# Top-64 masks moved to GpSimd, selection rounds reordered and expert weights loaded earlier in a two-layer language-model tower

### Which function is being tuned?

```python
def _L1_ffn_ref(x, input_patterns, process_input_weights, process_values, output_input_weights, output_patterns):
    K_INPUT, K_PROCESS, K_OUTPUT = (64, 128, 64)
    input_acts = _gelu(jnp.einsum('bsd,nd->bsn', x, input_patterns))          # 512 wide
    top_in_acts, top_in_idx = jax.lax.top_k(input_acts, K_INPUT)
    input_repr = jnp.zeros((B, S, n_in), dtype=x.dtype).at[bi, si, top_in_idx].set(top_in_acts)
    process_acts = _gelu(jnp.einsum('bsn,pn->bsp', input_repr, process_input_weights))   # 256 wide
    top_p_acts, top_p_idx = jax.lax.top_k(process_acts, K_PROCESS)
    sel_values = process_values[top_p_idx]
    p_weights = jax.nn.softmax(top_p_acts, axis=-1)
    agg_value = jnp.einsum('bsk,bskd->bsd', p_weights, sel_values)
    output_acts = _gelu(jnp.einsum('bsd,od->bso', agg_value, output_input_weights))      # 512 wide
    top_o_acts, top_o_idx = jax.lax.top_k(output_acts, K_OUTPUT)
    sel_patterns = output_patterns[top_o_idx]
    return jnp.einsum('bsk,bskm->bsm', top_o_acts, sel_patterns)
```

### Which lines change?

GpSimd gets a helper `pick`. For the two 512-wide selections (i = 0 and 2) it turns the work tile into a mask and multiplies it by the activations in place, for two tiles at a time; TensorE then transposes the work tile itself. The work and best tiles are four instead of two, the tile `chosen` is gone, and the first overwriting of a work tile waits until TensorE has turned its earlier content. The 256-wide selection keeps its mask on VectorE, also in place. GpSimd's program places the four picks of a group between its other duties, and fetches the rows of the next group inside the present one. On VectorE more of a step's selection rounds come ahead of the attention's work in the steps SC < s < SC + 6 and OUT + 1. The experts' weights, which GpSimd's queue loaded in the mix stage, are loaded in the first attention, and their tiles are allocated before it. Some semaphores are merged or renamed.

```diff
@@ first attention, GpSimd @@
+            keep["w_loads"] = 3
+            for name in ("w1", "w2", "b1"):
+                src = {"w1": d["w1b"][:, 0:2, 0:FF], "w2": d["w2"], "b1": d["w1b"][:, 0:2, FF:FF + 4]}[name]
+                pool.dma_start(keep[name][:], src).then_inc(keep["w_in"], 16)
@@ mix stage, GpSimd @@
-            for name in ("w1", "w2", "b1"):
-                src = {"w1": d["w1b"][:, 0:2, 0:FF], "w2": d["w2"], "b1": d["w1b"][:, 0:2, FF:FF + 4]}[name]
-                pool.dma_start(keep[name][:], src).then_inc(keep["w_in"], 16)
@@ tower @@
-        work = sb("work", [P, 2, N_IN])
-        best = sb("best", [P, 2, 8])
+        work = sb("work", [P, QT, N_IN])
+        best = sb("best", [P, QT, 8])
-        chosen = sb("chosen", [P, 2, N_IN])
@@ tower, GpSimd @@
-            def send(j, pair):
+            def send(j, pair, f):
...
                 for t in range(QT):
+                    if t == 2 and f is not None:
+                        pick(f, 0, 0)
                     for c in range(TOP):
                         nc.gpsimd.indirect_dma_start(
...
+            def pick(f, i, pair):
+
+                rounds = (R_IN, None, R_OUT)[i]
+                tiles = (2 * pair, 2 * pair + 1)
+                at = f * (4 * QT) + i * QT + 4 * pair
+                for b, t in enumerate(tiles):
+                    wait_apart(pool, cst, sm["cleared"],
+                               f * ND + (QT * (R_IN + R_PR) if i else 0) + 2 * (pair + 1) * rounds - 1 + b)
+                    nc.gpsimd.tensor_scalar(work[:, t, :], work[:, t, :], IS_GONE, None, ALU.is_lt).then_inc(sm["picked"], 1)
+                for b, t in enumerate(tiles):
+                    wait_apart(pool, cst, sm["picked"], at + b + 1)
+                    nc.gpsimd.tensor_tensor(work[:, t, :], work[:, t, :], (acts, None, oacts)[i][:, t, :],
+                                            ALU.mult).then_inc(sm["picked"], 1)
...
-            def one_group(j, pair, more):
-                fetch(j, pair)
+            def one_group(j, pair, pair_of_next, more, last=False):
...
+                f = j - 1 if not isinstance(j, int) or j else None
                 if more:
-                    send(j + 4, pair + 2)
+                    send(j + 4, pair + 2, f)
+                elif f is not None:
+                    pick(f, 0, 0)
                 wait_apart(pool, cst, sm["a_var2"], j + 1)
...
+                if f is not None:
+                    pick(f, 0, 1)
                 wait_apart(pool, cst, sm["f_var"], j + 1)
...
+                if f is not None:
+                    pick(f, 2, 0)
+                if not last:
+                    fetch(j + 1, pair_of_next)
+                if f is not None:
+                    pick(f, 2, 1)
@@ tower, TensorE @@
-                pe.wait_ge(sm["chosen_done"], ONE + f * (3 * QT) + n + 1)
+                if i == 1:
+                    pe.wait_ge(sm["pr_chosen"], ONE + f * QT + t + 1)
+                else:
+                    pe.wait_ge(sm["picked"], ONE + f * (4 * QT) + i * QT + 4 * (t // 2) + 3 + t % 2)
...
-                    last = tr(x2[:, col(c)], chosen[:, t % 2, col(c)], ident[:, :])
+                    last = tr(x2[:, col(c)], work[:, t, col(c)], ident[:, :])
@@ tower, VectorE, choose @@
+                    if r == 0 and (i or not isinstance(f, int) or f):
+
+                        wait_apart(v, cst, sm["f_ct"], f * (3 * QT) + (i - 1) * QT + t + 1)
                     wait_apart(v, cst, sm["found"], at + 1 + b)
-                    nc.vector.match_replace(work[:, b, 0:width], best[:, b, :], src[b], GONE).then_inc(sm["cleared"], 1)
-                if r < rounds - 1:
+                    nc.vector.match_replace(work[:, t, 0:width], best[:, t, :], src[b], GONE).then_inc(sm["cleared"], 1)
+                if r < rounds - 1 or i != 1:
                     return
...
-                    else:
-                        stt(out=ch, in0=wk, scalar=IS_GONE, in1=(acts, None, oacts)[i][:, t, :], op0=ALU.is_lt,
-                            op1=ALU.mult).then_inc(sm["chosen_done"], 1)
@@ tower, VectorE, one_pass @@
+                    first = 2 if SC < s < SC + 6 else 1
                     if f is not None:
-                        for i, n in todo[:1]:
+                        for i, n in todo[:first]:
                             choose(f, i, n)
...
-                    early = 3 if SC < s < SC + 6 else 1
+                    early = len(todo) if SC < s < SC + 6 or s == OUT + 1 else 1
                     if f is not None:
-                        for i, n in todo[1:early]:
+                        for i, n in todo[first:early]:
                             choose(f, i, n)
```

More of the change, by code:

```diff
@@ L246, in tokens_phase, with attention0_phase @@
     return sems + gathered
-def attention0_phase(nc, d, cst, scr):
+def attention0_phase(nc, d, cst, scr, keep):
     H, DK, NR = 8, 64, 2 * P - 1
@@ L713, in mix_phase @@
         WL = HG - 2
-        keep["w_loads"] = 3
         def before(n):
@@ L1129, in tower_phase @@
             a_rz a_on a_silu2 a_ot a_otc a_y h2_done f_stats f_var f_pool f_rstd f_norm f_t f_xt f_act f_acted found
-            cleared chosen_done f_ct f_ctc f_pr f_practed f_exp f_rz f_agg f_aggc f_oact f_oacted f_out f_res
-            out_done t_turned x_turned y_out ct_in xd_in idx_sent idx_got merged matched wk_done""".split()
+            cleared picked pr_chosen f_ct f_ctc f_pr f_practed f_exp f_rz f_agg f_aggc f_oact f_oacted f_out f_res
+            out_done t_turned x_turned y_out ct_in xd_in idx_sent idx_got merged wk_step""".split()
         sm = {n: sem(n) for n in names}
@@ L1278, in fetch @@
                     wait_apart(pool, cst, y_stored[i], (pair + 1) * (16 * 2 * (BS // RING)))
-                pool.wait_ge(sm["wk_done"], ONE + TOP)
+                pool.wait_ge(sm["wk_step"], ONE + 3 * TOP)
                 for t in range(QT):
@@ L1329, in one_group @@
                 nc.gpsimd.tensor_scalar(sh, sh, -1.0, None, ALU.mult).then_inc(sm["f_rstd"], 1)
-            for j in range(4):
-                send(j, j // 2)
-            with pool.Fori(0, G // 2 - 2) as pair:
+                if f is not None:
[4 more added lines that the diff above has]
+                    pick(f, 2, 1)
+            for j in range(4):
+                send(j, j // 2, None)
+            fetch(0, 0)
+            for j in range(2):
+                one_group(j, 0, (j + 1) // 2, True)
+            with pool.Fori(1, G // 2 - 2) as pair:
                 for i in range(2):
-                    one_group(pair * 2 + i, pair, True)
+                    one_group(pair * 2 + i, pair, pair + i, True)
             for j in range(G - 4, G):
-                one_group(j, j // 2, False)
+                one_group(j, j // 2, (j + 1) // 2, False, j == G - 1)
+            for i in (0, 2):
+                for pair in range(2):
+                    pick(G - 1, i, pair)
         @block.tensor
@@ L1761, in attention @@
                         if not isinstance(a, int) or a >= 1:
-                            act.wait_ge(sm["chosen_done"], ONE + (a - 1) * (3 * QT) + QT)
+                            act.wait_ge(sm["picked"], ONE + (a - 1) * (4 * QT) + 2 * QT)
                         nc.scalar.activation(acts[:, t, :], (x1, x0)[t % 2][:, :], ACT.Gelu).then_inc(sm["f_acted"], 1)
@@ L1800, in patterns @@
                     if t >= 2:
-                        act.wait_ge(sm["chosen_done"], ONE + f * (3 * QT) + QT + t - 1)
+                        act.wait_ge(sm["pr_chosen"], ONE + f * QT + t - 1)
                     nc.scalar.activation(pexp[:, t % 2, :], pacts[:, t, :], ACT.Exp, bias=ptop[:, t:t + 1]).then_inc(sm["f_exp"], 1)
@@ L1953, in choose @@
                 at = f * ND + QT * sum((R_IN, R_PR, R_OUT)[:i]) + 2 * n
-                src = [(acts, pacts, oacts)[i][:, t, :] if r == 0 else work[:, t % 2, 0:width] for t in tiles]
+                src = [(acts, pacts, oacts)[i][:, t, :] if r == 0 else work[:, t, 0:width] for t in tiles]
                 for b, t in enumerate(tiles):
@@ L1959, in choose @@
                         wait_apart(v, cst, sm["cleared"], at - 1 + b)
-                    nc.vector.max(best[:, b, :], src[b]).then_inc(sm["found"], 1)
+                    nc.vector.max(best[:, t, :], src[b]).then_inc(sm["found"], 1)
                 for b, t in enumerate(tiles):
@@ L1963, in choose @@
                         v.wait_ge(sm["found"], ONE + at + 1 + b)
-                        ts(ptop[:, t:t + 1], best[:, b, 0:1], -1.0, None, ALU.mult)
+                        ts(ptop[:, t:t + 1], best[:, t, 0:1], -1.0, None, ALU.mult)
+                    if r == 0 and (i or not isinstance(f, int) or f):
+                        wait_apart(v, cst, sm["f_ct"], f * (3 * QT) + (i - 1) * QT + t + 1)
                     wait_apart(v, cst, sm["found"], at + 1 + b)
-                    nc.vector.match_replace(work[:, b, 0:width], best[:, b, :], src[b], GONE).then_inc(sm["cleared"], 1)
-                if r < rounds - 1:
```

(33 more changed lines are left out.)

### What did one profiled run look like?

One profiled execution on the slowest core, in us unless ns is written; L12 is line 12 of the kernel. 1 busy time (PEld: TensorE's weight loads), 2 busy tenths in 40 slices (PEclk: granted clock), 3 DMA queues, 4 the chain that ended last, 5 costly groups with the idle time before them and its releaser, 6 DMA issues. The chain is left out here.

```text
span 4134.9 us, 77351 instructions
## 1 busy us (share of the span) xinstructions
PE 3130.3 (76%) x19594; PEld 2582.8 (62%) x19595; DVE 3157.2 (76%) x9366; ACT 1896.5 (46%) x5622; POOL 844.0 (20%) x1110
## 2 busy tenths in 40 slices
PE   1299999865397887887979788797887978767543
PEld 0178878764386676766767667676676767655422
DVE  5387787635101689989898898988989889899999
ACT  2274474322255454554544545455454545533311
POOL 7311010010612302213121230312303012021000
PEclk9999999977697978879788797877879788675555
DMA  2524223372452322213222232222313222100000
GB/s 88 175 71 141 94 94 134 112 256 87 137 159 74 96 57 81 79 55 96 62 75 65 70 92 54 81 64 73 86 50 87 58 67 75 42 20 11 3 3 3
DMA packets 247603, 333.80 MB, mean 81 GB/s; under 512 B 29227, under 2 KB 138047, under 8 KB 244799
## 3 DMA queue, kind: packets, MB, share of 16 engines
q1 hardware_dynamic: 222927, 264.97, 22.2%
q0 software_dynamic: 19264, 55.62, 4.3%
q10 hardware_dynamic: 5040, 8.98, 0.6%
HBM read 249.17 MB, written 92.87 MB: 83 GB/s over the span
## 5 line engine op out<-in xcount | busy, mean ns | idle before, releaser
L1966 DVE MATCH_REPLACE8 tow_work<-tow_best,tow_work 128x256 f32<-128x256 f32 (+1 forms) x1856 | 983.3, 537 | 0.0
L1960 DVE MAX8 tow_best<-tow_work 128x8 f32<-128x256 f32 (+1 forms) x1856 | 927.7, 541 | 13.5 <-issue 13.5
L1678 ACT ACTIVATE tow_hid<-tow_ps_h,tow_w1r 128x128 f32<-128x128 f32 x1536 | 421.9, 379 | 302.5 <-PE tow_ps_h L1367 289.9
L1367 PE MATMUL tow_ps_h<-tow_xs,tow_w1r 128*128 128x128 f32 x3072 | 485.8, 324 | 32.9 <-ACT tow_xs L1661 24.8
L1367 PEld LDWEIGHTS tow_ps_h<-tow_xs,tow_w1r 128*128 128x128 f32 x3072 | 455.7, 235 | 78.0 <-issue 44.7
L1391 PE MATMUL tow_ps_y<-w,tow_hid 128*128 x3072 | 412.6, 288 | 4.4 <-issue 2.3
L1391 PEld LDWEIGHTS tow_ps_y<-w,tow_hid 128*128 128x128 f32 x3072 | 388.4, 202 | 31.5 <-issue 26.0
L1283 POOL DMA_INDIRECT tow_yg<-scr_ys,tow_idx_back x256 | 253.6, 990 | 323.8 <-DMA scr_ys<-tow_ys 239.7
L1779 ACT COPY tow_ch_t<-tow_ps_x 128x512 f32<-128x512 f32 (+1 forms) x192 | 99.5, 518 | 446.4 <-PE tow_ps_x L1509 443.3
L1323 POOL TENSOR_SCALAR tow_pool_tmp<-tow_mv 128x4 f32<-128x4 f32 x16 | 3.6, 225 | 1426.7 <-DVE tow_mv L1937 1426.7
L1267 POOL DMA_INDIRECT scr_xs<-tow_xd,tow_idx_out x256 | 251.7, 983 | 88.6 <-issue 76.4
(11 more groups left out here) (244 smaller groups left out, 6126.5 us busy)
## 6 DMA issues: line engine op xcount, KB each, us to landing
tow_w1r<-in_w1b SPq DMA_DIRECT2D x384, 258.0 KB
att_rel_v<-in_pv SPq DMA_DIRECT2D x128, 256.0 KB, 3.0
tow_xr<-scr_xs SPq DMA_DIRECT2D x192, 128.0 KB
scr_ys<-tow_ys SPq DMA_DIRECT2D x192, 128.0 KB, 2.1
att_xg<-scr_xt SPq DMA_DIRECT2D x64, 256.0 KB, 2.7
scr_o<-att_o_t SPq DMA_DIRECT2D x16, 1024.0 KB, 4.8
mix_og<-scr_o SPq DMA_DIRECT2D x16, 1024.0 KB, 6.5
scr_xs<-in_wt POOLq DMA_DIRECT2D x8, 768.0 KB, 11.6
```

The lines of the kernel that those rows point to most:

```text
L1367: last = mm(ps_h[n % 2][:, col(c)], w1r[:, s % RING, b, col(c)], xs[:, s % 2, col(b)], start=True, stop=True)
L1678: last = nc.scalar.activation(hid[:, s % 2, c, b * P:(b + 1) * P], ps_h[n % 2][:, c * P:(c + 1) * P], ACT.Gelu, bias=w1r[:, s % RING, b, F ...
L1960: nc.vector.max(best[:, b, :], src[b]).then_inc(sm["found"], 1)
L1966: nc.vector.match_replace(work[:, b, 0:width], best[:, b, :], src[b], GONE).then_inc(sm["cleared"], 1)
```

### How long did it take before?

| what | value |
|---|---|
| median of 3 runs | 4136.48 us (4135.3 to 4139.81) |
| the profiled execution's own time | 4136.71 us |
| its span in the profile | 4134.9 us |
| busy: TensorE (PE), weight load (PEld) | 3130.3 us (76%), 2582.8 us (62%) |
| busy: VectorE (DVE) | 3157.2 us (76%) |
| busy: ScalarE (ACT), GpSimd (POOL) | 1896.5 us (46%), 844.0 us (20%) |
| `match_replace`, 1856 times | 983.3 us, 537 ns each |
| `max`, 1856 times | 927.7 us, 541 ns each |
| a GpSimd copy, 128x512 f32 (L545) | 613 ns |
| load of the experts' second weights in the mix stage | 4608 KB, 18.1 us to landing |
| from 900 to 1000 us: DMA share, rate | 0.49, 156 GB/s |

### Did it help?

Run time went up by 3.3%.

| | before | after |
|---|---|---|
| median of 3 runs | 4136.48 us | 4276.14 us (4272.49 to 4279.07) |
| ratio to before | 1 | 1.0333 (95% interval 1.0317 to 1.0349) |
| span of the profiled execution | 4134.9 us | 4274.3 us |

The change made the kernel 3.3% slower; the forecast was 2.4% faster. First the line of busy times on the profile's page of after (us and share of the span for each engine).

The account below looks back on a forecast made before the run. The prediction took VectorE as nearest its limit in the tower loop. 16 passes times (5.5 + 3 - 3) us is 88 us, plus 12 for loads: 100 us off, so 4036 us, between 3965 and 4110.

Parts of the forecast that it names:

- I charge 3 us a pass: Tower loop: GpSimd's first pick ahead of the inverse roots and last pick behind sixteen row fetches cost 3 us a pass.
- process activations come late: Tower loop, slower case: TensorE waits for GpSimd, these activations come late, and VectorE idles by more than it saved.
- The first pick's place: Tower loop: between token sends and inverse roots for query and key transposes, where TensorE waits 3.5 us; within 3 us charged.
- GpSimd's price: Tower loop: two operations per mask-and-multiply, 0.6 to 1.3 us each, some 16 us a pass on a mostly idle engine.
- VectorE as the limit: Tower loop: VectorE is nearest its limit; removing eight mask-and-multiply instructions saves 5.5 us a pass, about 87 us over 16 groups.
- The order of rounds: Tower loop: selection rounds ahead of waits fill 3 us of VectorE's 15 us of waits a pass.
- The early loads: Mix stage: taking 4.6 MB of weight loads out of its dense transfers gains 12 of 18.1 us.
- The route to a slower kernel: Tower loop: GpSimd reaches picks and roots 8 to 10 us late each pass; about 4170 us, chance of slower 0.08.

### Why was the prediction wrong?

The main cause, shown by runs: GpSimd hands the chosen tiles over late, and TensorE, which takes its work in order, stops at their transposes with the shared experts' product behind them; VectorE then idles at the add that needs this product (136.8 us of 1700 us, against 5.2 us before). The largest part is the queue. Moving one pick of two tiles from behind sixteen row fetches to behind eight, with nothing else altered, took the kernel from 4276.1 to 4180.6 us, and that wait to 58.0 us. With the output selection's masks put back on VectorE, which takes two of the four picks of a pass away, it took 4143.4 us.

**The sum of the whole.** With no masks for the 512-wide selections on any engine, and the rest of the change kept, the kernel took 4066.5 us; with them on VectorE 4119.4 us (53 us); with them on GpSimd as the change has it 4276.1 us (210 us). Of the 210 us, 95.5 go when the last pick stands behind eight fetches instead of sixteen, 71.0 more (4180.6 to 4109.6 us) when GpSimd only multiplies, and 43 are left for the multiplications and the remaining places; the shares are those of this order of steps. Against the kernel before that is 17 us won by the order of rounds, the four work tiles and the early loads together, 53 us won by taking the masks off VectorE, and 210 us lost on GpSimd: 140 us slower.

**The step that failed: "I charge 3 us a pass" for GpSimd's picks.** Measured, the picks cost 13 us a pass (the 210 us over 16 groups), 6 of them for the last pick's place behind the second eight fetches alone (95.5 us). The prediction had seen that the last pick would stand behind sixteen row fetches, and charged 3 us for this and for the first pick's place together. The numbers were in the trace of before: a fetch is issued each 1.25 us, so sixteen take 20 us; they began at 2241.65 us in one pass and ended at 2262.1 us, while VectorE had cleared the last tile at 2255.1 us and masked it by 2256.3 us:

```profile
2241.65 1.11 POOL L1283 DMA_INDIRECT tow_yg<-scr_ys,tow_idx_back  x1 [21.02 <-DMA scr_ys<-tow_ys]
...
2261.16 0.95 POOL L1283 DMA_INDIRECT tow_yg<-scr_ys,tow_idx_back  x1 [0.30 <-issue]
```

```profile
2255.01 1.28 DVE L1982 SCALAR_TENSOR_TENSOR tow_chosen<-tow_work,tow_oacts 128x512 f32<-128x512 f32 x2
```

Put behind those fetches the pick could not start before 2262.1 us, and two tiles then need 5.5 us. So a delay of some 11 us can be worked out from the trace of before for that pass. In the pass after it the fetches ran from 2398.25 to 2419.1 us and the last tile was ready only at 2433.3, so there the trace of before shows no queue; the change made its own, since the pick of the first two tiles now stands ahead of the fetches and waits 8.33 us for VectorE, and the fetches began 15 us after the inverse roots instead of 1 us.

**What waits behind the late tile.** The prediction asked whether process activations come late. It did not ask what else stands behind the transposes in TensorE's order. There the second shared experts' product stands, and VectorE's add of it; before, that add waited 5.2 us in 1700 us, so nothing pointed to it as a limit. After, it waited 136.8 us. A wait that is near zero can be one with no slack left: with all masks on VectorE and only the rest of the change kept, it was already 37.7 us.

**The first pick's place.** The prediction feared for the inverse roots, and with them for TensorE's wait at the query and key transposes. That wait hardly grew (34.8 us before, 40.5 us after, in 1700 us). The input selection's picks cost 24 us (4143.4 us with them alone on GpSimd, 4119.4 us with none there), and they show as VectorE's wait at the row maxima, 111.2 us against 68.4 us; by what route was not followed.

**GpSimd's price.** The estimate was 0.6 to 1.3 us for each operation, from a copy of 613 ns. Measured were 1.50 us for the comparison and 1.27 us for the product, 22 us a pass instead of 16. The copy was the wrong row to scale from, since neither a comparison with a constant nor a product of two inputs is a copy. The price counted twice: a pick holds the tiles back by 5.5 us, and it shifts everything behind it on GpSimd. Leaving the comparison out while the last pick stood behind eight fetches was worth 71 us, 37% of the 192 us of GpSimd's work that it took away. The Trainium skill, GPSIMD Engine Reference, section "Elementwise — side-by-side cycle accounting", gives about 2.6 cycles an element for a two-input operation; at the 1.2 GHz by which that section counts, 512 elements would be an estimated 1.1 us before the fixed cost, with which the 1.27 us agree. The same page of the Trainium skill, section "Engine selection", calls one-input operations roughly line-rate; the one-input comparison here took longer than the product, 1.50 us, so the measurement decides.

**VectorE as the limit.** Right in direction, too large in size: the prediction counted all of the 5.5 us a pass as won. With the masks left out altogether 53 of 88 us came off, 3.3 us a pass. The 5.5 us add up durations that overlap (and a pass takes 174 to 177 us, not the 170 us that the prediction read off): two masks in a row take 1.20 us up to the start of the next instruction, and VectorE's busy time fell by 77 us. VectorE has the most busy time, but it and TensorE wait for each other round the pass, and part of the freed time turns up as VectorE's wait at the shared add (61.9 us without masks, 37.7 us with them on VectorE). In the tail, where VectorE is busy 95% of the time, the change did win: 184.9 us from the last residual add to the end became 176.8 us. But most of that is not the picks' doing: with all masks on VectorE and the rest of the change kept, the tail took 179.8 us (one trace of each kernel).

**The order of rounds.** The sign was right. With the picks kept, the old order of rounds took 4307.2 us against 4276.1, so the new one is worth 31 us there, 1.9 us a pass, where the prediction counted 3. It did fill waits: VectorE's wait at the residual add, over the whole trace, is 65.2 us before, 64.0 us with the old order and the picks, and 8.8 us after. Without picks, it and the other two parts were worth 17 us together; how these 17 us divide was not run.

**The early loads.** The prediction counted 12 us. The mix stage did become shorter, by 10 us: from its first to its last residual add it took 123.0 us before (843.3 to 966.3) and 113.2 us after (850.7 to 963.9). But it began 7.4 us later. In the first 200 us of the program, where the loads now lie, TensorE was busy for 25.4 us instead of 31.2, and the 4608 KB took 45.8 us to land, against 18.1 us in the mix stage; that the loads made the later start fits this but is not shown, since no run moved them alone. At the first VectorE instruction of the tower the gain is 2 us (1034.3 to 1032.3 us). In the traces of the six other kernels, which load as early, that instruction starts between 1021.6 and 1034.0 us, so one trace does not settle the term.

**The chance.** The route to a slower kernel that the prediction named, GpSimd reaching the picks 8 to 10 us late in each pass, is close to what happened; it was given 4170 us and a chance of 0.08. With the 11 us in view it should have been the likeliest case.

**TensorE's clock.** The mean granted clock fell from 0.821 to 0.809 over the span, and TensorE's busy time rose by 48 us for the same work. The rows tie at least part of it to the late tile: behind the wait of 10.12 us the granted clock was 0.50 where it had been 1.00, and the same sixteen products took 3.62 us instead of 1.95. So the lower clock adds to what the wait costs. It is not a rival cause by itself: with the last pick behind eight fetches and only the product on GpSimd the mean clock was 0.815 to 0.820, below the 0.821 to 0.827 of the kernel before beside it, and yet it took 4109.6 us, 26 us less. How much of the 140 us is the clock's was not separated.

### What carries over to other kernels?

Before work goes to an engine that is "80% idle", read that engine's timeline at the moment when the work becomes ready: what stands in its queue then, when that ends, and who waits for the result in order. Idle time elsewhere in the pass is of no use to a handover. Follow a late result through the consumer's whole order, since the first thing to suffer may be an unrelated product that merely stands behind it. Last, price an operation from a row of the same kind of operation on that engine, or give it a wide range.

### What did the runs show of the hardware that was not expected?

On GpSimd the one-input comparison with a constant (128x512 f32, in place) took 1.50 us, longer than the two-input product of the same shape with 1.27 us, and 2.4 times the 0.613 us of a copy. The starts agree: two comparisons took 2.92 us up to the start of the products behind them (2273.44 to 2276.36 us).
